# Norms on PSUM, attention divided after the values: a two-layer sandwich block on eight cores

### What is the reference?

```python
# block 1, per sample of 256 tokens x 128
y    = layernorm(layernorm(x)) * norm_g
q, k = l2norm(y @ Wq per head), l2norm(y @ Wk);  v = y @ Wv
o    = softmax(16 * q @ k.T) @ v                  # 8 heads, one k and v
x    = x + layernorm(layernorm(o @ Wout) * out_norm_g)
# block 2 on h = layernorm(x), for l in 0, 1
q, k, v = split(shift_token(h) @ wqkv[l])         # 8 heads of 64
q, k = rotary(l2norm(q) * qs), rotary(l2norm(k) * ks)
h    = h + (softmax(mask(8 * q @ k.T)) @ v) @ wo[l]     # windows of 64, look back one
u    = layernorm(shift_token(h)) * lg + lb
a, g = split(u @ w1[l] + b1);  h = h + (a * gelu(g)) @ w2[l] + b2
out  = x + layernorm(h)
```

### Which lines change?

Identity, shift and corner are built on POOL by memset and affine_select; POOL also fills the rotary tables that DVE filled. The first norm only subtracts the mean; q and k need no scale because they are normalized, their floors are scaled by the variance, and v is scaled where it is copied. Later norms keep their data in PSUM and subtract the mean ahead of the inverse root, so that one DVE instruction scales and adds the residual; ACT copies x1 and the early half of hm. In the layers the probabilities are transposed as the exponential left them, the values have a column of ones, the product comes out as heads and sums by query, DVE divides it, PE transposes it, and ACT copies it. The orders in `TURNS` are new for all engines.

```diff
+            for step, (tile, ahead) in enumerate(((ident, 0), (shift, 1), (corner, 1 - P))):
+                pool.memset(tile[:, :], 0.0).then_inc(s_const, 1)
+                pool.wait_ge(s_const, 2 * step + 1)
+                pool.affine_select(tile[:, :], tile[:, :], [[-1, P]], ALU.not_equal, 1.0, base=ahead,
+                                   channel_multiplier=1).then_inc(s_const, 1)
...
+                        if n == 0 and i == 0:
+                            yield
+                            fill_rotary_tables()          # now on POOL, taken from DVE
...
-                    for e in range(2):
-                        yield
-                        pool.wait_ge(rs_ready[i], part_at(l, e))
-                        probs = pb[i][:, e, :, :]
-                        pool.tensor_tensor(probs, probs, rsm[i][:, e, :].unsqueeze(2).broadcast_to([P, PAIRS, P]),
-                                           ALU.mult).then_inc(pn_ready[i], 1)
...
-                    act.activation(v1[s][:, t, 0:DH], A[:, P + DH:P + 2 * DH], copy).then_inc(kv_sb[i], 1)
+                    act.wait_ge(rstd_ready[i], 1)
+                    act.activation(v1[s][:, t, 0:DH], A[:, P + DH:P + 2 * DH], affine,
+                                   scale=rstd[i][:, 0:1]).then_inc(kv_sb[i], 1)
...
+                    yield
+                    act.wait_ge(h_ready[i], 1)
+                    act.activation(x1[i][:, :], B[:, 0:P], copy).then_inc(xT_sb[i], 1)
...
-                            ins = act.activation(pb[i][:, e, c, :], bank[:, cols(c)], ACT.Exp,
-                                                 bias=nmax[i][:, e, c:c + 1], accum_out=psm[i][:, e, c:c + 1])
+                            ins = act.activation(pb[i][:, e, c, :], bank[:, cols(c)], ACT.Exp, bias=nmax[i][:, e, c:c + 1])
...
+                    yield
+                    act.wait_ge(h_ready[i], entering(l) + 1)
+                    act.activation(B[:, 0:64], hm[i][l][:, 0:64], copy).then_inc(xT_sb[i], 1)
...
+                def centred(at):
+                    dve.tensor_scalar(at, at, mv[i][:, 0:1], None, ALU.subtract).then_inc(own[i], 1)
+                    links[i] += 1
+
+                def scaled_onto(dst, src, base):
+                    dve.wait_ge(own[i], links[i])
+                    return dve.scalar_tensor_tensor(out=dst, in0=src, scalar=rstd[i][:, 0:1], in1=base,
+                                                    op0=ALU.mult, op1=ALU.add)
...
+                def normed_heads(n):
+                    dve.wait_ge(ao_ps[i], n)
+                    sums = heads_and_sums(ps[i])
+                    link(dve.reciprocal(rsm[i][:, :, :], sums[:, :, :, DH]))
+                    dve.tensor_tensor(o[i][:, 0:INNER].rearrange("p (a h d) -> p a h d", a=2, d=DH), sums[:, :, :, 0:DH],
+                                      rsm[i][:, :, :].unsqueeze(3).broadcast_to([P, 2, HEADS // 2, DH]),
+                                      ALU.mult).then_inc(ao_sb[i], 1)
...
                     dve.wait_ge(s_ld[i], 16)
                     stats(xin[i][:, :])
+                    dve.tensor_scalar(y[i][:, :], xin[i][:, :], mv[i][:, 0:1], None, ALU.subtract).then_inc(y_ready[i], 1)
                     variance(1.0 + EPS, EPS * EPS)
...
-                    link(normed(y[i][:, :], y[i][:, :]))
-                    dve.tensor_tensor(x1[i][:, :], xin[i][:, :], y[i][:, :], ALU.add).then_inc(x1_ready[i], 1)
+                    scaled_onto(pr, scaled, xin[i][:, :]).then_inc(x1_ready[i], 1)
...
-                    for e in range(2):
-                        yield
-                        dve.wait_ge(p_sb[i], score_at(l, e))
-                        dve.reciprocal(rsm[i][:, e, :], psm[i][:, e, :]).then_inc(rs_ready[i], 1)
+                    yield
+                    normed_heads(2 + l)
...
-                    late = A[:, 0:64]
-                    stats(hm[i][l][:, 0:64], late)
+                    stats(B[:, 0:64], A[:, 0:64])
                     variance()
                     yield
                     dve.wait_ge(rstd_ready[i], 4 + l)
-                    normed(y[i][:, 0:64], hm[i][l][:, 0:64])
-                    normed(y[i][:, 64:128], late).then_inc(y_ready[i], 1)
+                    dve.tensor_scalar(y[i][:, :].rearrange("p (b d) -> p b d", b=2)[:, ::-1, :], ps[i][:, :, 0:64],
+                                      mv[i][:, 0:1], rstd[i][:, 0:1], ALU.subtract, ALU.mult).then_inc(y_ready[i], 1)
...
-                    for c in range(PAIRS):
-                        for queries, v in values:
-                            for e in range(2):
-                                ins = pe.matmul(A[half(e), c * P + queries.start:c * P + queries.stop],
-                                                v[:, head_cols(c, e)], pT[i][:, e, c, queries], start=True, stop=True)
-                    ins.then_inc(oT_ps[i], 1)
+                    held = heads_and_sums(ps[i])
+                    for n in range(HEADS):
+                        for w in range(2):
+                            ins = pe.matmul(held[half(w), n // PAIRS, n % PAIRS, :], pT[i][:, n % 2, n // 2, half(w)],
+                                            values[w][:, n, :], start=True, stop=True)
+                    ins.then_inc(ao_ps[i], 1)
+                    yield
+                    pe.wait_ge(ao_sb[i], 2 + l)
+                    transposes(A, o[i][:, 0:INNER]).then_inc(oT_ps[i], 1)
```

More of the change, by code:

```diff
@@ L32 @@
 CORES = 8
-FIRST_LOADS, ROTARY_LOADS, LAYER_LOADS, FFN_LOADS = 2, 8, 1 + DEPTH, 5 + 4 * DEPTH
+FIRST_LOADS, ROTARY_LOADS, LAYER_LOADS, FFN_LOADS = 2, 6, 1 + DEPTH, 5 + 4 * DEPTH
 SAMPLES_PER_CORE = 2
@@ L36 @@
 STREAMS = SAMPLES_PER_CORE * TILES
-PRESETS = 2 + 4 * STREAMS + SAMPLES_PER_CORE
+PRESETS = sum((
+    1,
+    1,
+    STREAMS,
+    STREAMS,
+    SAMPLES_PER_CORE * DEPTH,
+    SAMPLES_PER_CORE))
 def shape_constants():
@@ L68, in shape_constants @@
         "mask": np.ascontiguousarray(mask.transpose(1, 0, 2).reshape(P, -1)),
-        "ident": np.eye(P, dtype=np.float32),
-        "shift": shift,
-        "corner": corner,
     }
 def sandwich_kernel(nc: bass.Bass, x, norm_g, Wq, Wkv, Wout, out_norm_g, wqkv, q_scale, k_scale, wo,
-                    ln_g, ln_b, w1, b1, w2, b2, rot_c, mask_c, ident_c, shift_c, corner_c, out):
+                    ln_g, ln_b, w1, b1, w2, b2, rot_c, mask_c, out):
     SAMPLES = x.shape[0]
@@ L165, in sandwich_kernel @@
         kT = per_sample_layer("kT", [P, PAIRS, TOK])
-        v8 = per_sample_layer("v8_", [P, TILES, INNER])
-        vm = per_sample_layer("vm", [P, INNER])
+        v8 = per_sample_layer("v8_", [P, TILES, HEADS, DH + 1])
+        vm = per_sample_layer("vm", [P, HEADS, DH + 1])
         ps = per_stream(lambda i: ctx.enter_context(nc.psum_tensor(f"ps{i}", [P, 2, 512], F32)))
@@ L179, in sandwich_kernel @@
         s_init = sem("presets_done")
+        s_const = sem("identity_and_shifts_built")
         s_st = sem("out_stored")
@@ L235, in part_at, with summed_at, entering, tile_at @@
             return 2 * l + part + 1
+        def summed_at(l, part):
+            return 2 * part_at(l, part) - 1
+        def entering(l):
+            return 2 * l + 1
+        BEFORE = 2
+        COPIES = 3
+        def tile_at(l):
+            return BEFORE + COPIES * l + 1
+        def early_at(l):
+            return BEFORE + COPIES * l + 2
+        def normed_at(l):
+            return BEFORE + COPIES * (l + 1)
         def score_at(l, e):
@@ L262, in load_x @@
                 sp.dma_start(xin[i][:, :], x[s, cols(t), :]).then_inc(s_ld[i], 16)
[L264 to L267, removed]
+            for i in range(STREAMS):
                 load_x(i)
@@ L306, in layer_attention @@
                         for e in range(2):
-                            sp.dma_start(vm[s][l][half(e), :], v8[s][l][half(1 - e), e, :]).then_inc(s_dma[s], 16)
+                            sp.dma_start(vm[s][l][half(e), :, :], v8[s][l][half(1 - e), e, :, :]).then_inc(s_dma[s], 16)
                 def last_norm():
@@ L311, in last_norm @@
                     sp.wait_ge(x1_ready[i], 2)
-                    sp.dma_start(out[s, cols(t), :], x1[i][:, :]).then_inc(s_st, 16)
+                    sp.dma_start(out[s, cols(t), :], y[i][:, :]).then_inc(s_st, 16)
                 return nothing, layer_attention, nothing, last_norm
@@ L329, in _, with fill_rotary_tables @@
                 pool.memset(v1[s][:, :, DH], 1.0).then_inc(s_init, 1)
+                for l in range(DEPTH):
+                    pool.memset(v8[s][l][:, :, :, DH], 1.0).then_inc(s_init, 1)
             pool.wait_ge(s_init, PRESETS)
+            def fill_rotary_tables():
+                pool.wait_ge(s_lr, 16 * ROTARY_LOADS)
+                for l in range(DEPTH):
+                    for part in range(2):
+                        qs = qks[:, l, part, :].unsqueeze(1).broadcast_to([P, TILES, DH])
+                        pool.tensor_tensor(tab[l][:, :, part, 0, :], rot[:, :, part, 0, :], qs, ALU.mult)
+                        for a in range(2):
```

(93 more changed lines are left out.)

18 lines of the change are left out of this document (3 added, 15 removed).

### What does the profiler show before the change?

One profiled execution on the slowest core, in us unless ns is written; L12 is line 12 of the kernel. 1 busy time (PEld: TensorE's weight loads), 2 busy tenths in 40 slices (PEclk: granted clock), 3 DMA queues, 4 the chain that ended last, 5 costly groups with the idle time before them and its releaser, 6 DMA issues.

```text
span 143.0 us, 3584 instructions; the slowest of 8 cores (140.6 to 143.1 us)
## 1 busy us (share of the span) xinstructions
PE 127.3 (89%) x1336; PEld 91.2 (64%) x1336; DVE 100.1 (70%) x304; ACT 100.4 (70%) x317; POOL 67.6 (47%) x96
## 2 busy tenths in 40 slices
PE   4998789998999898699789999989999899999980
PEld 1354529856476565377678855857657477998970
DVE  1556525479998999978853889688399667137894
ACT  3136792457473579798599998856999999965620
POOL 4330000031285777699742068473479996513122
PEclk9999999999999999999999999999999999999997
DMA  2739994000000020000300000000000041000011
GB/s 85 201 96 295 299 281 82 9 0 7 0 5 0 0 63 15 0 0 7 73 0 7 0 2 0 0 5 0 0 0 5 0 108 45 0 5 0 2 37 37
DMA packets 8482, 6.33 MB, mean 44 GB/s; under 512 B 3173, under 2 KB 7185, under 8 KB 8465
## 3 DMA queue, kind: packets, MB, share of 16 engines
q1 hardware_dynamic: 8033, 5.78, 14.8%
q10 hardware_dynamic: 432, 0.33, 0.7%
HBM read 4.79 MB, written 0.26 MB: 35 GB/s over the span
## 4 chain that ended last, share of the span: by engine, by line
PE 60%; DVE 20%; ACT 9%; issue 3%; DMA 3%; POOL 2%; SPq 1%; POOLq 0%; ACTq 0%; DVEq 0%
PE ps L757 11%; PE ps L704 6%; PE ps L853 6%; PE ps L743 6%; PE ps L699 5%; PE ps L811 5%; PE ps L827 4%; DVE y L547 4%; PE ps L715 4%; PE ps L864 3%; DVE st L538 3%; DMA ident<-in_ident_dram 3%; PE ps L803 2%; ACT p L434 2%; DVE mv L539 2%
## 5 line engine op out<-in xcount | busy, mean ns | idle before, releaser
L335 POOL TENSOR_TENSOR rstd<-arg,halfpow 128x1 f32<-128x1 f32 x24 | 13.2, 552 | 57.8 <-DVE arg L542 34.7
L757 PE MATMUL ps<-wqkv_s,xTs 128*128 128x512 f32 x48 | 23.6, 604 | 0.0
L478 ACT ACTIVATE ta<-ps,nmax 128x128 f32<-128x128 f32 x64 | 22.8, 376 | 0.8 <-DVE nmax L634 0.7
L346 POOL TENSOR_TENSOR ta<-ta,tb 128x512 f32<-128x512 f32 x16 | 20.4, 1274 | 4.6 <-DVE tb L615 4.4
L356 POOL TENSOR_TENSOR ta<-ta,rn 128x512 f32<-128x512 f32 x16 | 16.7, 1043 | 6.3 <-ACT rn L407 5.1
L362 POOL TENSOR_TENSOR ta<-ta,rsm 128x512 f32<-128x512 f32 x16 | 16.7, 1046 | 3.5 <-DVE rsm L639 3.3
L478 ACT ACTIVATION_READ_ACCUMULATOR ta<-ps,nmax 128x1 f32 x64 | 13.8, 216 | 0.0
L455 ACT ACTIVATE tc<-ps 128x512 f32<-128x512 f32 x16 | 9.6, 600 | 5.0 <-PE ps L757 4.8
L853 PE MATMUL ps<-xT,w_s 128*128 128x128 f32 (+1 forms) x96 | 12.4, 278 | 0.2 <-ACT xT L494 0.2
L699 PE MATMUL ps<-ident,ta 128*128 128x128 f32 x84 | 12.3, 275 | 0.0
L634 DVE TENSOR_REDUCE nmax<-ps 128x4 f32<-128x512 f32 x16 | 10.8, 681 | 1.7 <-PE ps L803 1.6
(11 more groups left out here) (99 smaller groups left out, 276.6 us busy)
## 6 DMA issues: line engine op xcount, KB each, us to landing
wqkv_s<-in_L_ffn_wqkv_dram SPq DMA_DIRECT2D x2, 768.0 KB, 9.1
vm<-v SPq DMA_DIRECT2D x8, 128.0 KB, 2.4
w_s<-in_L_ffn_w_dram SPq DMA_DIRECT2D x1, 682.0 KB
wo_s<-in_L_ffn_wo_dram SPq DMA_DIRECT2D x1, 512.0 KB, 12.5
xin<-in_L_attn_x_dram SPq DMA_DIRECT2D x4, 64.0 KB, 3.6
wq_s<-in_L_attn_Wq_dram ACTq DMA_DIRECT2D x1, 256.0 KB, 3.3
wout_s<-in_L_attn_Wout_dram SPq DMA_DIRECT2D x1, 256.0 KB, 4.4
rot<-in_rot_dram SPq DMA_DIRECT2D x1, 256.0 KB, 5.9
```

The source lines that it names most:

```text
L335: pool.tensor_tensor(rstd[i][:, :], arg[i][:, :], halfpow[:, :], ALU.pow).then_inc(rstd_ready[i], 1)
L346: pool.tensor_tensor(t1[i][:, this], t1[i][:, this], t2[i][:, this], ALU.add).then_inc(qk_rot[i], 1)
L478: ins = act.activation(pb[i][:, e, c, :], bank[:, cols(c)], ACT.Exp, bias=nmax[i][:, e, c:c + 1], accum_out=psm[i][:, e, c:c + 1])
L757: pe.matmul(bank, xTs[s][l][:, cols(t)], wqkv_s[l][:, columns[part]], start=True, stop=True).then_inc(qkv_ps[i], 1)
```

### What were the times without the change?

| what | value |
|---|---|
| time, median of 3 runs | 145.64 us (lowest 145.37) |
| profiled execution, its time and the span of its slowest core | 145.7 us, 143.1 us |
| PE busy | 127.3 us, 89% of the span |
| DVE, ACT, POOL busy | 100.1, 100.4, 67.6 us |
| chain that ended last, by engine | PE 60%, DVE 20%, ACT 9%, issue 3%, DMA 3%, POOL 2% |
| PE busy from 0 to 20, 60 to 80, 80 to 100, 120 to 143 us | 14.66, 18.58, 19.08, 18.81 us |
| ACT busy from 100 to 120 us | 19.53 us |
| DVE busy from 40 to 60 us | 18.67 us |
| PE waited for DVE's y, for qT of ACT, for DVE's h | 3.1, 1.7, 2.0 us |

### Faster or slower?

New time over old: 1.0875, so slower.

The changed kernel took 158.23 us (four executions, 157.74 to 158.26). The comparison gives a ratio of 1.0875 [1.0829, 1.0922] to the kernel before. That ratio sets executions of the changed kernel in which cores had a lowered TensorE clock against those of the kernel before at the full clock. Of the kernel before there were four timed executions by then, besides the profiled one of 145.7 us: 145.64, 145.37, 157.8 and 157.94 us, the last of them beside the changed kernel.

The account below looks back on a forecast made before the run. PE was taken to bound the middle, with head and tail serial chains of DVE, ACT and PE. Terms +3.5 - 2 - 2.5 - 1.2 - 2 = -4.2 us gave about 141.2 us, range 137 to 145.

Parts of the forecast that it names:

- 3.5 us for the new transposes: Layers: four PE transposes of the divided heads, 0.44 us in each of eight stream-layers, add 3.5 us of PE work.
- The value product as dear as before: Layers: 32 matmuls a stream and layer take about 1.0 us, as much as the old product's 1.08 us.
- 1.2 us at the start: Start: inverse root (0.60 us) leaves the path and the identity need not be awaited, saving about 1.2 us.
- The waits: Savings where PE waited: 2 us for ACT, 2.5 us for feed-forward norm, 2 us for other norms and tables.
- 2 us for ScalarE's saved sum reads: Layers: ACT loses 13.8 us of sum reads against perhaps 3 us of new copies; mostly hidden, 2 us counted.
- 2.5 us for the feed-forward norm that reads PSUM: Feed-forward norm: two instructions of 1.48 us become one PSUM read of about 0.4 us, about four times on the chain.
- 2 us for the other norms and the tables: Second norms and the last one: merged instructions and rotary tables gone from DVE save 2 us.

### Why was the prediction wrong, and where it was right?

The prediction was about 141.2 us, 3% faster. The measured time was 158.23 us, 9% slower.

**The main cause of the 158.23 us is a lowered TensorE clock, which the same kernel kept in every later execution.** In the profiled execution all cores had a granted clock of 0.81 from about 16 us to the end. In each of the four executions two or more cores averaged 0.83 and spanned about 156 us, and in three of them other cores kept 0.99 to 1.00 and spanned 136.3 to 139.1 us. The identical kernel, timed three more times in turn with the kernel before, took 140.81, 140.85 and 140.87 us against 145.83, 145.98 and 145.97 us: ratios 0.9655, 0.9663 and 0.9661, with the clock kept in 17 of 17 executions (0.97 at the least). The kernel before had the same trouble where the first measurement was made: 157.94 us in its one execution beside the changed kernel, and 157.8 us in one of the three ahead of it. No clock was recorded for those two, so that they were at the lower clock is inferred from their time.

On this the Trainium skill, "TensorE: Matmul & The Clock Gate", in its Part 1, describes a limiter of peak current that takes TensorE to 13/16 of its clock once three cores of a die run dense matmuls. The measured 0.81 is that ratio. By the same page of the Trainium skill the whole die is taken and an all-core kernel with dense matmuls should budget the lower clock; here the runs differ. The dies are cores 0 to 3 and 4 to 7, but cores fell in pairs (2 to 5 alone in one execution, 6 and 7 alone in another), and 17 executions of the changed kernel on eight busy cores never left 0.97 to 1.00.

Two rival causes were tried, both at times when the clock did not fall to 0.81 in the unedited kernels either. So these runs show that neither brings the lower clock on by itself, and leave open whether it adds to the chance. The first rival is the new head, since the clock fell ahead of the layers: the kernel before with that head alone kept 0.99 or more in 9 of 9 executions. The second is the fuller TensorE: with the new transposes done five times over, 16 more in each stream-layer, the clock stayed at 0.99 or more in 5 of 5. That run made TensorE busy for longer, not more densely (96.6 of the 97 us from 31 to 128 us, against 96.3 us), so it is weak. More telling is what TensorE had done up to 15.5 us, where the clock fell: on the slowest core 38 matmul records, busy for 10.42 us. A core of the changed kernel that kept its clock had the same 38 records and 10.41 us there, and the slowest core of the kernel before, which kept it too, 36 records and 11.25 us. So the load before the fall doesn't tell the two cases apart. One execution in eight with the transposes doubled did fall, to 0.76 to 0.86. What stays open is whether, at a place or moment where the clock does fall, the change makes it fall more often: there it fell in four of four executions of the changed kernel, and by the times in two of four of the kernel before (one of one beside it), too few to tell. The later measurements were made on three chips; on which chip the first was made is not on record.

**The step that failed is that the sum was worked out at one clock.** The highest time known of the kernel before was 157.8 us, 8% over its median, and neither the sum nor the range had a term for it. If the kernel before was at the lower clock in its two long executions, the gain is gone there: 158.23 us against 157.8 and 157.94 us. The clock cost the changed kernel 158.23 - 140.85 = 17.4 us and the kernel before, by their mean of 157.87 us, 157.87 - 145.6 = 12.3 us. TensorE has 78% of the chain of waits in the changed kernel and had 60% before, and only TensorE's share is stretched. What the change took from VectorE, ScalarE and GpSimd doesn't shorten a chain that the slowed TensorE holds for 90%.

**At the full clock the forecast was right in size, in part by luck.** The forecast of 4.4 us less compares with 5.0 us measured (145.83 - 140.81). Its terms add up to 4.2 us, which from 145.64 us gives 141.4 us and not 141.2; this slip changes nothing below. One term gave nothing and the others gave more than was counted.

- *3.5 us for the new transposes: right.* Each further set, made by repeating them, costs 3.5 us (13.8 us for four sets), and 3.8 us when done once more.
- *The value product as dear as before: right.* It takes 1.08 us for 32 matmul records in both chains; the streams that had only 16 records before took 1.02 us.
- *1.2 us at the start: wrong.* The step was that TensorE starts sooner because the inverse root and the identity load leave its path. With this head alone the kernel before became 1.1 us slower. In the changed kernel the centred y was indeed begun at 4.5 us and not at 6.4 us, but the warm-up matmuls wait for all presets, now longer by the built constants; they start at 3.97 us and not at 2.07 us, hold TensorE for 3.62 us, and the first transposes queue behind them. The ten transposes that follow the first large products began later too, at 13.9 to 14.3 us against 12.2 to 13.3 us (on the cores where each pair of large matmuls took 1.02 us). With the old head put back into the changed kernel, together with the order of VectorE that it needs, the kernel took 1.1 us more. So the head's worth depends on the order around it.
- *The waits: larger than the 6.5 us counted.* These were 2 us for ScalarE's saved sum reads, 2.5 us for the feed-forward norm that reads PSUM, and 2 us for the other norms and the tables. TensorE's waits for another engine, its first one left out, added up to 10.6 us before (3.1 for y, 2.0 for h, 1.7 for qT and smaller ones) and 1.8 us after. That is 8.8 us gained. Less the 3.5 us of transposes and the 1.9 us by which its first matmul comes later (3.97 against 2.07 us), 3.4 us are left, near the 4.0 us by which the profiled spans differ. The other 1 us of the 5.0 lies outside the span from first to last instruction (145.7 - 143.1 = 2.6 us before, 140.84 - 139.1 = 1.7 us after), and no run shows what it is.

Nearly all of the gain within the span lies in the middle. Here are the 100 us from 20 us on, before and after (stretch, its length, busy time and instructions of PE, PEld, DVE, ACT and POOL, granted clock, DMA share, GB/s):

```profile
20.00:120.00 100.00, 92.62 (x1071) 66.22 (x1071) 77.67 (x219) 77.53 (x249) 57.01 (x58) 1.00 0.09 21
```

```profile
20.00:120.00 100.00, 99.54 (x1237) 74.27 (x1235) 74.89 (x204) 79.54 (x218) 43.21 (x44) 1.00 0.08 18
```

TensorE was idle for 7.4 us of them before and for 0.5 us after. In the first 20 us it was idle for 5.3 and 5.4 us, behind 120 us for 4.3 and 4.1 us. ScalarE was hardly lighter where 2 us had been counted for it: from 100 to 120 us it was busy 19.53 us before and 19.28 us after, yet TensorE went from 18.57 us busy to 20.00.

TensorE's waits in the changed kernel at the full clock (what waited, for whom, us in all, times, longest):

```profile
PE ps L719 <- POOL v L344: 4.0, 1, 4.0
PE ps L744 <- ACT xT L438: 1.1, 2, 0.8
PE ps L761 <- ACT first_kT L456: 0.3, 1, 0.3
PE ps L826 <- ACT qT L499: 0.2, 1, 0.2
PE ps L853 <- ACT tc L513: 0.2, 1, 0.2
```

There is no row for VectorE's y or h any more, which had 3.1 and 2.0 us. One size behind that shows in the feed-forward norm. Its instructions in the kernel before (count, shortest, median and longest time in ns, first and last start):

```profile
L547 DVE SCALAR_TENSOR_TENSOR y<-ps,mv,rstd x12: 270/276/351, 69.6 to 140.5; 128x64 f32<-128x64 f32 x8, 128x128 f32<-128x128 f32 x4
L547 DVE SCALAR_TENSOR_TENSOR y<-hm,mv,rstd x8: 271/743/1278, 68.4 to 132.6; 128x64 f32<-128x64 f32 x8
```

and in the changed kernel:

```profile
L683 DVE TENSOR_SCALAR y<-ps,mv,rstd x8: 398/410/410, 67.8 to 130.1; 128x128 f32<-128x128 f32 x8
```

One instruction on twice the columns takes 398 to 410 ns where the one that read hm from SBUF took anything from 271 to 1278 ns. The 1.48 us for the pair that the forecast started from was the longest of those on the chain of waits; it had the pair three times, at 1.35, 1.48 and 1.26 us. The chain of the changed kernel has the new form twice, for 0.42 and 0.32 us.

ScalarE's sum reads (13.8 us of busy time) are gone as planned, and its exponentials take what they took, 378 ns. How the 8.8 us divide between ScalarE, the norms, the tables and the new orders was not measured: only the head was taken out by itself.

### What carries over to other kernels?

Before a change is judged, look at the granted clock of every core and at the highest time of the kernel before: where one kernel has two times 8% apart, a change worth 3% can be measured as 9% slower, and the spans by core within one execution (139.1 us at 1.00, 156 us at 0.81) tell the two apart. A change that trades other engines' work for TensorE's gains at the full clock and may gain nothing once TensorE is slowed, so if both clocks occur, forecast both. Look at what warm-up matmuls wait for: behind all presets they turned a saved wait into a later start. That they would cost less if they waited only for the tile that they read is likely, but no run tried it.

### What did the runs show of the hardware?

- The granted clock fell from 1.00 to 0.81 within about 1 us, between 15 and 16 us of the span on all eight cores of one execution, and stayed there to the end. Large matmuls then took 1.22 times as long, small ones 1.14 times (1.72 to 2.10 us for four records of 512 columns, 1.08 to 1.23 us for 32 records of 65 columns). In other executions cores averaged other values over the whole span: 0.76, 0.86, 0.92, 0.975.
- At a granted clock of 1.00 the first large products still took one of two times. These are two records of 512 columns on cores 0 and 6 in one execution of the changed kernel:

```profile
8.80 1.02 PE L745 MATMUL ps<-wq_s,xT 128*128 128x512 f32 x2
```

```profile
9.10 1.91 PE L745 MATMUL ps<-wq_s,xT 128*128 128x512 f32 x2
```

  The five cores with 1.02 us spanned 136.4 to 136.8 us, the three with 1.91 us 138.8 to 139.1 us. The kernel before splits alike: 140.6 to 141.7 us on six cores, 143.0 and 143.1 us on two. This is the 2 us by which cores differ at the full clock, and one such core sets the time. The row of the granted clock doesn't show it, and what decides it stayed open.
- VectorE's instruction with both tensor inputs in SBUF took longer beside one of GpSimd. In the kernel before, at 94 us, on 64 columns:

```profile
93.93 1.26 POOL L346 TENSOR_TENSOR ta<-ta,tb 128x512 f32<-128x512 f32 x1
94.00 1.28 DVE L547 SCALAR_TENSOR_TENSOR y<-hm,mv,rstd 128x64 f32<-128x64 f32 x1 [0.66 <-POOL rstd L335]
```

  It begins just after GpSimd's and ends 0.09 us after it; the shortest of its kind took 0.27 us. At 118.37 us another took 1.05 us, beside a GpSimd multiply of 1.04 us that began at 118.30 us. The Trainium skill, "SBUF — State Buffer", section "Who interferes with whom", says that a VectorE instruction with two SBUF inputs contends with a GpSimd instruction that reads SBUF, and that one with at most one SBUF input, outside the two-port modes, does not. The trace agrees: the new form, whose tensor comes from PSUM, kept 398 to 410 ns in all eight places, one of them (67.8 us) beside this row of the chain of the changed kernel:

```profile
67.42 1.25 POOL ta L377
```
- GpSimd builds a 128x128 identity in 0.20 us (memset) and 0.29 us (select), cheap by itself; three of them in a row ahead of everything are what counted.
